# Two PSUM banks taken in turns by the weight products of a transformer layer

**Profiler page.** One profiled execution on the slowest core, in us unless ns is written; L12 is line 12 of the kernel. 1 busy time (PEld: TensorE's weight loads), 2 busy tenths in 40 slices (PEclk: granted clock), 3 DMA queues, 4 the chain that ended last, 5 costly groups with the idle time before them and its releaser, 6 DMA issues.

```text
span 587.3 us, 7743 instructions
## 1 busy us (share of the span) xinstructions
PE 550.8 (94%) x2938; PEld 441.0 (75%) x2938; DVE 337.1 (57%) x426; ACT 269.4 (46%) x331; POOL 40.1 (7%) x32
## 2 busy tenths in 40 slices
PE   0698787999999999999999999999999999999997
PEld 0243344888888888888888888888888888987885
DVE  4485667755766444664447644476095586587420
ACT  2695456434465343653435534345153263542310
POOL 5000000002500000000000000000000000019000
PEclk9999999999999999999999999999999999999999
DMA  8999998996664455544555445574259411967310
GB/s 330 421 420 422 422 419 345 321 343 207 211 216 148 151 195 177 193 144 159 189 179 187 143 166 191 176 252 144 73 184 311 149 39 42 319 251 249 110 37 36
DMA packets 55704, 127.30 MB, mean 217 GB/s; under 512 B 3712, under 2 KB 37504, under 8 KB 50816
## 3 DMA queue, kind: packets, MB, share of 16 engines
q1 hardware_dynamic: 55104, 122.78, 58.9%
q0 software_dynamic: 576, 4.19, 1.8%
HBM read 124.86 MB, written 2.10 MB: 216 GB/s over the span
## 4 chain that ended last, share of the span: by engine, by line
PE 84%; DMA 12%; DVE 2%; SPq 1%; ACT 1%; issue 0%; ACTq 0%; DVEq 0%
PE ps L989 44%; PE ps L1009 20%; PE ps L1019 10%; DMA ctx_raw<-ctx_pieces 8%; DMA raw<-qkv_pieces 4%; PE ps L934 2%; PE ps L1080 1%; PE ps L1103 1%; PE ps L1090 1%; PE ps L1195 1%; DVE rows L616 1%; PE ps L948 1%; PE ps L1209 1%; SPq L230 1%; SPq L211 0%
## 5 line engine op out<-in xcount | busy, mean ns | idle before, releaser
L706 DVE TENSOR_TENSOR w_lo<-raw,w_hi 128x2048 fp32r<-128x2048 f32 x80 | 190.1, 2384 | 121.4 <-ACT w_hi L408 121.2
L408 ACT ACTIVATE w_hi<-raw 128x2048 fp32r<-128x2048 f32 (+1 forms) x84 | 155.8, 1859 | 188.9 <-PE ps L989 118.4
L989 PE MATMUL ps<-w_hi,xT 128*128 128x512 f32 x512 | 158.8, 391 | 2.4 <-ACT w_hi L408 2.1
L1009 PE MATMUL ps<-xT,w_hi 128*128 128x512 f32 x512 | 124.0, 394 | 0.0
L989 PEld LDWEIGHTS ps<-w_hi,xT 128*128 128x128 f32 x512 | 95.8, 188 | 23.7 <-issue 1.8
L1009 PEld LDWEIGHTS ps<-xT,w_hi 128*128 128x128 f32 x512 | 93.9, 188 | 19.8 <-issue 0.5
L989 PE MATMUL ps<-w_lo,xT 128*128 128x512 f32 x256 | 97.7, 389 | 0.0
L1019 PEld LDWEIGHTS ps<-xT,w_lo 128*128 128x128 f32 x512 | 65.6, 191 | 2.5
L1019 PE MATMUL ps<-xT,w_lo 128*128 128x256 f32 x512 | 66.4, 283 | 0.0
L934 PE MATMUL ps<-rows,soft 128*128 128x512 f16 x128 | 50.2, 392 | 10.2 <-ACT rows L351 8.3
L989 PEld LDWEIGHTS ps<-w_lo,xT 128*128 128x128 f32 x256 | 48.1, 188 | 9.8
(11 more groups left out here) (109 smaller groups left out, 373.9 us busy)
## 6 DMA issues: line engine op xcount, KB each, us to landing
raw<-qkv_pieces SPq DMA_DIRECT2D x96, 512.0 KB, 4.9
ctx_raw<-ctx_pieces SPq DMA_DIRECT2D x32, 1024.0 KB, 17.6
raw<-ow_pieces SPq DMA_DIRECT2D x32, 512.0 KB, 4.6
raw<-base_pieces SPq DMA_DIRECT2D x32, 512.0 KB, 5.3
x<-x_in SPq DMA_DIRECT2D x2, 1024.0 KB, 10.3
out<-x SPq DMA_DIRECT2D x8, 256.0 KB, 4.3
raw<-aw_pieces SPq DMA_DIRECT2D x8, 136.0 KB, 2.1
rows<-v_bias_in POOLq DMA_DIRECT2D x1, 1024.0 KB, 6.2
```

The lines of the kernel that those rows point to most:

```text
L408: act.activation(dst, src, ACT.Copy).then_inc(w_hi_ready, 1)
L706: dve.tensor_tensor(dst, src, hi, ALU.subtract).then_inc(w_ready, 1)
L989: ins = pe.matmul(ps[:, first_bank + b, :], a[:, kt, tok], w[:, j, cols], start=kt == 0 and n == 0, stop=closes and kt == KT - 1 and n == ...
L1009: pe.matmul(ps[:, (SET_B if pair else SET_A) + t, :], w_hi[:, i, cols], xT[:, kt, :, :].rearrange("p a n -> p (a n)"), start=kt == 0, stop ...
```

**Starting point.**

| | before |
|---|---|
| median of 3 runs | 588.54 us |
| profiled execution, its own time | 589.12 us |
| its span in the trace | 587.3 us |
| PE busy | 550.8 us (94%), 2938 matmuls |
| PE weight loads | 441.0 us (75%) |
| VectorE busy | 337.1 us (57%) |
| ScalarE busy | 269.4 us (46%) |
| TensorE on the chain that ended last | 84% of the span |
| DMA on that chain | 12% |
| PE idle on ScalarE's `w_hi`, all weight products together | 2.1 us |

**Reference program.**

```python
x = x + matmul(fake_quant(layernorm(x)), fake_quant(ctx_4096))     # (2,128,2048) x (2,2048,2048)
h = layernorm(x)
qkv = h @ attn_qkvw + attn_qkvb                                    # 2048 x 6144
...
x = x + ctx @ attn_ow + attn_ob                                    # 2048 x 2048
h = layernorm(x)
x = x + h @ W_base.T + b_base + experts(h)                         # 2048 x 2048, eight rank-16 pairs
```

**Patch.** In `tokens_piece` the loop over the batches goes inside the loops over contraction tiles and products, so that consecutive matmuls write the banks of batch 0 and batch 1 in turns where a call has both batches. Calls with one batch keep their order. In the trains of q and k the loop over the two tiles goes inside the loop over contraction tiles, so the two banks of a set alternate there too. `features_first`, which waited for the store of v of batch 0, ran the train of tile 0, then waited for batch 1 and ran tile 1, now waits for both stores ahead of the first matmul. In the product with the experts' matrices the batches move inside the contraction tiles. The number of matmuls, their shapes and their operands are the same.

```diff
--- before.py
+++ after.py
@@ -979,14 +979,14 @@
 
             def tokens_piece(lhs_hi, lhs_lo, j, first_bank, batches, closes=True, products=ALL):
 
-                for b in batches:
-                    tok = slice(b * T, (b + 1) * T)
-                    for k in range(KP):
-                        kt = j * KP + k
-                        cols = slice(k * COLS, (k + 1) * COLS)
-                        for n in products:
-                            a, w = ((lhs_hi, w_hi), (lhs_hi, w_lo), (lhs_lo, w_hi))[n]
-                            ins = pe.matmul(ps[:, first_bank + b, :], a[:, kt, tok], w[:, j, cols],
+                for k in range(KP):
+                    kt = j * KP + k
+                    cols = slice(k * COLS, (k + 1) * COLS)
+                    for n in products:
+                        a, w = ((lhs_hi, w_hi), (lhs_hi, w_lo), (lhs_lo, w_hi))[n]
+                        for b in batches:
+                            ins = pe.matmul(ps[:, first_bank + b, :], a[:, kt, b * T:(b + 1) * T], w[:, j, cols],
                                             start=kt == 0 and n == 0,
                                             stop=closes and kt == KT - 1 and n == products[-1])
                 return ins
@@ -999,45 +999,43 @@
                     piece_ready(w, j)
                     tokens_piece(lhs_hi, lhs_lo, j, bank, range(B)).then_inc(w_used, 1)
 
-            def features_high(i, t):
+            def features_high(i):
 
 
                 pair, half = i // 2, i % 2
                 for k in range(KT // 2):
                     kt = half * KT // 2 + k
-                    cols = slice((2 * k + t) * P, (2 * k + t + 1) * P)
-                    pe.matmul(ps[:, (SET_B if pair else SET_A) + t, :], w_hi[:, i, cols],
-                              xT[:, kt, :, :].rearrange("p a n -> p (a n)"),
-                              start=kt == 0, stop=False, skip_group_check=True)
-
-            def features_low(i, t):
+                    for t in range(2):
+                        cols = slice((2 * k + t) * P, (2 * k + t + 1) * P)
+                        pe.matmul(ps[:, (SET_B if pair else SET_A) + t, :], w_hi[:, i, cols],
+                                  xT[:, kt, :, :].rearrange("p a n -> p (a n)"),
+                                  start=kt == 0, stop=False, skip_group_check=True)
+            def features_low(i):
 
                 pair, half = i // 2, i % 2
                 for k in range(KT // 2):
                     kt = half * KT // 2 + k
-                    cols = slice((2 * k + t) * P, (2 * k + t + 1) * P)
-                    ins = pe.matmul(ps[:, (SET_B if pair else SET_A) + t, 0:B * T], w_lo[:, i, cols],
-                                    xT_hi[:, kt, :], start=False, stop=kt == KT - 1, skip_group_check=True)
+                    for t in range(2):
+                        cols = slice((2 * k + t) * P, (2 * k + t + 1) * P)
+                        ins = pe.matmul(ps[:, (SET_B if pair else SET_A) + t, 0:B * T], w_lo[:, i, cols],
+                                        xT_hi[:, kt, :], start=False, stop=kt == KT - 1, skip_group_check=True)
                 return ins
 
             def features_piece(w, i):
 
                 pe.wait_ge(w_hi_ready, PIECES * w + i + 1)
-                features_high(i, 0)
-                features_high(i, 1)
+                features_high(i)
                 piece_ready(w, i)
-                features_low(i, 0)
-                features_low(i, 1).then_inc(w_used, 1)
+                features_low(i).then_inc(w_used, 1)
 
             def features_first(w, g):
 
                 pe.wait_ge(w_hi_ready, PIECES * w + 1)
-                for t in range(B):
-                    pe.wait_ge(v_stored, B * (g - 1) + t + 1)
-                    features_high(0, t)
+                pe.wait_ge(v_stored, B * g)
+                features_high(0)
                 piece_ready(w, 0)
-                features_low(0, 0)
-                features_low(0, 1).then_inc(w_used, 1)
+                features_low(0).then_inc(w_used, 1)
 
 
 
@@ -1187,9 +1185,9 @@
 
             for j in range(PIECES):
                 piece_ready(LORA, j)
-                for b in range(B):
-                    for k in range(KP):
-                        kt = j * KP + k
+                for k in range(KP):
+                    kt = j * KP + k
+                    for b in range(B):
 
                         for n, (a, width) in enumerate(((xT_hi, 2 * AW), (xT_lo, AW))):
                             ins = pe.matmul(ps[:, 4 + b, 0:width], a[:, kt, b * T:(b + 1) * T],
```

**Outcome.** New time over old: 1.0019, so close to no change.

| | before | after |
|---|---|---|
| median | 588.54 us (9 runs, 588.19 to 589.17) | 590.03 us (9 runs, 589.14 to 590.38) |
| ratio after / before | | 1.0019, 95% interval 1.0010 to 1.0028 |
| profiled execution / its span | 589.12 / 587.3 us | 590.09 / 588.3 us |
| PE, VectorE, ScalarE busy | 550.8, 337.1, 269.4 us | 551.2, 337.1, 269.4 us |
| PE waiting for VectorE's store of v | 0 us | 0.8 us, 2 times |

The kernel became slower by 0.19%, a little clear of noise. The answer for the earlier trace rows is PE's timeline in the same base chunk with both batches, now with the banks in turns, and then the last chunk with one batch.

A forecast was written before the change was run, and what follows sets the result against it. TensorE's trains were taken to bound the kernel, so only matmul start distances or a new wait could move the end: 588.54 + 2 x 0.5 = 589.5 us, range 588.2 to 590.5, with nothing from alternation.

The forecast's parts named there:

- The joined wait: First q train of the last two groups: waiting for both stores of v starts it 0.5 us later each.
- about 0.1 us for the semaphore: Added between the end of the two v stores at 313.52 and the start of the q train.
- three outcomes: Whole kernel: faster by over 0.2%, chance 0.2; within 0.2%, chance 0.48; slower by over 0.2%, chance 0.32.
- The step: Base chunk with both batches: 72 distances with six bank changes average 226.7 ns, so alternating banks brings nothing.
- The rival: Some 1,770 matmuls whose neighbours change: strict alternation removes 11 ns each, 19.5 us, giving 570 us; chance of faster 0.2.
- the 11 ns: Gap per matmul between fp32r trains at 226.7 ns and the fp16 context product at 215.8; bank or operand type makes it.

**Why the prediction was right.**

**The joined wait is the main cause.** The change let the first q train of a group wait for the stores of both batches of v, where it had waited for one batch at a time. With this wait alone put into the kernel before, and no weight train alternating, the kernel took 589.78 us against 588.75 on the same chip, ratio 1.0014 (1.0005 to 1.0023). With this first train put back to its old order and waits in the changed kernel, every other weight train alternating, it took 588.57 us, ratio 0.9996 (0.9987 to 1.0005). The two stores take 1.29 us together on VectorE. The first store frees the bank that the train's first eight matmuls write, and in the old order PE began with them while the second store still ran: the last group's train started at 313.10, 0.42 us ahead of the stores' end at 313.52. In the new order the first two matmuls need one bank each, and the kernel waits for both stores ahead of the first: the train starts at 314.04, 0.06 us behind their end at 313.98.

**The size.** The forecast was 0.5 us at each of two groups, 1.0 us in all, for 589.5 us. The traces give 0.50 and 0.51 us; since the profiled execution was 0.04 us ahead before the first wait, the output projection starts 0.97 us later. PE shows 0.8 us of idle time ended by the stores, and the rest is in the first train of 16, which takes 3.96 us on the chain behind an idle PE where it took 3.85. The forecast had added about 0.1 us for the semaphore to the end of the stores, a term for which it named no row; in the changed kernel 0.06 us lie between the end of the second store and the train. The medians differ by 1.49 us, 590.03 against 588.54. The ratio of 1.0019 is 1.1 us, its interval allows 0.6 to 1.65 us, and with the wait alone the medians differed by 1.03 us, so the half microsecond above the traces' 0.97 is within the scatter: five of the nine times after lie at 590.0 us or above and four below 589.5, and the median of nine would fall among the lower four if one of the five moved over. Of the three outcomes the forecast had given most, 0.48, to a time within 0.2% of before and 0.32 to one slower by more; the measured 0.19%, with 0.10 to 0.28% as the interval, lies at that border, so the runs do not tell these two apart.

**The alternation brings nothing.** The step was to read it from the old order: there the bank changed after every twelve matmuls, and a stretch with six such changes had the same 226.7 ns from one matmul's start to the next as a stretch in one bank. It held under strict alternation: in a chunk of the last weight product, with fp32r operands, 66 distances, each with a change of bank, took 226.7 ns each, and 39 in one bank took 226.7 ns as well. With every other train alternating and the first q train put back, the time was that of before, at most 0.3 us more and 0.8 us less by the interval.

**The rival.** The prediction gave a chance of 0.2 to a kernel faster by over 0.2%, and named as the strongest way there that strict alternation removes the 11 ns by which the fp16 context product, which alternates, is quicker from start to start (215.8 ns), for some 570 us. That reading mixed up two differences: the context product differs in its bank order and in its operand type. With fp16 operands in two chunks of the last weight product, distances were 215.8 ns in turns and 215.9 ns in one bank. The type makes the difference, and the change left the type alone. The Trainium skill, "TensorE: Matmul & The Clock Gate", section "Back-to-back issue gap", gives N/2.4 + 2.5 ns for an isolated matmul of N columns at the higher clock, which is an estimate of 215.8 ns for 512, and says that this over-counts for a sustained stream of that width, which it puts at about 131 ns. The sustained fp16 trains here, at a granted clock of 1.00, are at the isolated figure, 215.8 ns, and no train of 512 columns comes near 131; the fp32r trains, at 226.7, are above both. The same page, section "Weight-path perf modes — Fast Weight Load (FWL) and DoubleRow", says that a non-FP32 weight of 128 columns loads about twice as fast; the trace agrees, with 98 ns for fp16 and 188 for fp32r, but no run shows that the load is what sets the distance.

**What to carry to other kernels.**

Before an order of banks is changed, look for a train that already changes banks now and then: if the distance at the change is the same as inside a bank, expect nothing of alternating, as here, where 226.7 ns stayed 226.7 ns. Two tiles run one after the other let the second tile's bank be emptied during the first tile's train; interleaving them makes the first matmuls wait for both, and that price is read from the end of the later store against the train's start. When two trains differ in speed, list all that differs between them (type, bank, shape) before one of them is taken for the cause.

**What was not expected.**

The page's busy times fell where the time did not. These are the groups of the weight products after, by line (busy us, mean ns of one, idle before):

```profile
L989 PE MATMUL ps<-w_hi,xT 128*128 128x512 f32 x512 | 145.9, 391 | 2.4 <-ACT w_hi L408 2.1
...
L989 PE MATMUL ps<-w_lo,xT 128*128 128x512 f32 x256 | 84.7, 389 | 0.0
```

Before, the same groups had the same count and the same mean, and more busy time:

```profile
L989 PE MATMUL ps<-w_hi,xT 128*128 128x512 f32 x512 | 158.8, 391 | 2.4 <-ACT w_hi L408 2.1
...
L989 PE MATMUL ps<-w_lo,xT 128*128 128x512 f32 x256 | 97.7, 389 | 0.0
```

All five groups of that line together went from 406.7 to 359.4 us, 47 us less, while PE's whole busy time went from 550.8 to 551.2 us and the kernel became slower. A matmul is recorded with 0.39 us and the next one starts 0.227 us later, so neighbours overlap, and a group's busy time counts an overlap once. The change put matmuls of one group next to each other, which the rows show as "x2" pairs of 0.62 us in place of two singles of 0.39. The Trainium skill, "Trainium Kernel Development and Optimization", section "Performance Expectations", says in its paragraph on reading a trace that matmul busy time is a bad metric for how close a kernel is to roofline, because matmuls are pipelined. This case agrees that it misleads: 47 us of these groups' busy time are gone, and none of the kernel's time. The distance from start to start is the number to read.
